# ScalarE's order within a step: copies and activations of the layers first, then the widening of byte blocks

### What is the reference?

```python
edge_index = jnp.stack([src, dst])
x = _layernorm(x + _L0_gnn_ref(x, src, dst, edge_weight, w_self, w_neigh))        # weighted segment sum, two products, row norm
x = _layernorm(x + _L1_gnn_ref(x, edge_index, W1, b1, W2, b2, eps, gamma, beta))  # three GIN layers, see below
x = _layernorm(x + _L2_gnn_ref(x, ..., src, dst))                                 # graph convolution, top-2 mixture of 64 experts, batch norm
x = _layernorm(x + _L3_gnn_ref(x, src, dst, edge_weight, weight, diag, bias))     # weighted segment sum, one product

def _gin_layer(h, src, dst, W1, b1, W2, b2, eps, gamma, beta):
    agg = segment_sum(h[src], dst, num_segments=6250)
    z = (1.0 + eps) * h + agg
    m = relu(z @ W1 + b1) @ W2 + b2
    return relu(_layer_norm(m + h, gamma, beta))
```

### What was edited?

In each step, ScalarE's widening of the two chunks for the next step moves from ahead of the copies out of finished builds and the events of the layers to behind them. No instruction is added or taken away and no semaphore's count changes.

```diff
                     if k == 3 and g == 3:
                         act.wait_ge(s_deg, 2)
-                    for of, e in WIDEN.get((k, g), []):
-                        widen(of, e)
                     for u, n in build_step(k, g):
                         block_copies(u, n)
                     for name, p in events(k, g):
...
                             normalise(k, p)
                         if name == "GT":
                             gate_copy(p)
+                    for of, e in WIDEN.get((k, g), []):
+                        widen(of, e)
                     for b, n in bin_step(k, g):
                         if n == 11:
                             keep_bins(b)
```

### What does the profiler show before the change?

The page is one execution under the profiler, slowest core; times in us unless marked ns, Lnnn a source line. Parts: engine busy times, 40 slices in busy tenths (PEclk is TensorE's granted clock), DMA queues, the critical chain, the costliest instruction groups (busy, mean ns, idle before and its releaser), DMA issues.

```text
span 5331.8 us, 94713 instructions
## 1 busy us (share of the span) xinstructions
PE 4573.0 (86%) x30541; PEld 4023.4 (75%) x30541; DVE 3897.9 (73%) x13997; ACT 2240.0 (42%) x5711; POOL 3533.9 (66%) x3561
## 2 busy tenths in 40 slices
PE   5999997688887998878888799985989967999997
PEld 3878775488886888868888688884888834888885
DVE  6888889298897999959998455557777646555553
ACT  3888886233332333324444233331333313444442
POOL 6776767677775777767777577772333363777776
PEclk9999999899998999979999799997999968999998
DMA  6444444788888888899988988884999943444343
GB/s 162 132 130 123 131 130 136 240 264 268 266 271 306 267 268 265 268 311 288 288 288 280 317 263 261 262 253 150 313 312 312 302 140 96 112 113 113 112 113 99
DMA packets 623132, 1162.87 MB, mean 218 GB/s; under 512 B 111690, under 2 KB 362696, under 8 KB 622348
## 3 DMA queue, kind: packets, MB, share of 16 engines
q0 software_dynamic: 232544, 720.10, 44.7%
q1 hardware_dynamic: 390090, 436.63, 25.0%
HBM read 1044.61 MB, written 113.05 MB: 217 GB/s over the span
## 4 chain that ended last, share of the span: by engine, by line
PE 26%; POOL 20%; DMA 12%; DVE 11%; issue 10%; ACT 0%; SPq 0%; DVEq 0%; POOLq 0%; ACTq 0%
POOL slot_rows L2367 15%; DMA slot_rows<-planes,REC 6%; PE PS L2696 4%; PE PS L2705 4%; PE PS L2528 3%; PE PS L2466 3%; PE PS L2443 3%; POOL ring L2367 3%; DMA plane_rows<-planes 2%; PE PS L2440 2%; PE PS L2488 2%; DVE slot_picks L3045 2%; PE PS L2591 2%; POOL more L2367 1%; DMA ring<-expert_outputs,ring 1%
## 5 line engine op out<-in xcount | busy, mean ns | idle before, releaser
L2367 POOL DMA_INDIRECT slot_rows<-planes,REC x1944 | 1880.7, 967 | 715.4 <-issue 613.3
L2466 PE MATMUL PS<-plane_rows,wide_blocks 128*128 128x256 f32 (+1 forms) x8624 | 1229.4, 295 | 20.5 <-DVE plane_rows L3426 12.1
L2466 PEld LDWEIGHTS PS<-plane_rows,wide_blocks 128*128 128x128 f32 x8624 | 1119.3, 196 | 31.4 <-DVE plane_rows L3426 12.3
L2910 ACT ACTIVATE wide_blocks<-HH 128x512 fp32r<-128x512 uint8 x1232 | 685.6, 574 | 748.8 <-PE PS L2466 697.2
L2440 PE MATMUL PS<-slot_rows,slot_picks 128*128 128x256 f32 (+1 forms) x3888 | 709.6, 303 | 272.6 <-DMA slot_rows<-planes,REC 266.5
L2440 PEld LDWEIGHTS PS<-slot_rows,slot_picks 128*128 128x128 f32 x3888 | 558.4, 197 | 364.2 <-DMA slot_rows<-planes,REC 320.8
L2367 POOL DMA_INDIRECT ring<-in_x,REC x555 | 535.7, 965 | 219.3 <-issue 154.0
L2443 PE MATMUL PS<-ring,pick 128*128 128x256 f32 x2082 | 575.9, 406 | 121.7 <-DMA ring<-in_x,REC 66.4
L2367 POOL DMA_INDIRECT ring<-table,REC x486 | 467.2, 961 | 225.6 <-issue 213.7
L2443 PEld LDWEIGHTS PS<-ring,pick 128*128 128x128 f32 x2082 | 391.2, 199 | 240.3 <-DMA ring<-in_x,REC 85.5
L3045 DVE TENSOR_SCALAR slot_picks<-iotab,REC 128x128 fp32r<-128x128 bf16 x1944 | 448.8, 303 | 73.3 <-PE PS L2440 69.1
(11 more groups left out here) (367 smaller groups left out, 8262.6 us busy)
## 6 DMA issues: line engine op xcount, KB each, us to landing
HH<-in_L_gnn_w SPq DMA_DIRECT2D x240, 512.0 KB, 6.0
HH<-dense_blocks SPq DMA_DIRECT2D x616, 112.0 KB
planes<-HN SPq DMA_DIRECT2D x196, 256.0 KB, 4.5
plane_rows<-planes SPq DMA_DIRECT2D x64, 768.0 KB, 8.4
slot_rows<-planes,REC POOLq DMA_INDIRECT x1944
HS<-planes SPq DMA_DIRECT2D x147, 128.0 KB
dense_blocks<-HH SPq DMA_DIRECT2D x22, 784.0 KB, 3.8
more<-in_L_gnn_b SPq DMA_DIRECT2D x120, 128.0 KB, 7.1
```

The costliest lines, as they stand in the source:

```text
L2367: pool.indirect_dma_start(to, None, planes[k] if dense else tables[k], bass.IndirectOffsetOnAxis(ap=at_rows, axis=0)).then_inc(s_slot[slot ...
L2466: last = mm(bank(5 + n % 2, w), WIDE[:, at_block:at_block + P], plane(m, t, w), start=t == 0 and m == 0, stop=t == NT - 1 and m == 1, skip ...
L2910: fn(WIDE[:, e % XA * XW:e % XA * XW + w], AB[n % QA][:, lo:lo + w], ACT.Copy).then_inc(s_ax, 1)
```

### What were the times without the change?

| | value |
|---|---|
| time, median of 3 (lowest to highest) | 5322.05 us (5320.56 to 5322.59) |
| profiled execution: its own time, its span | 5333.61 us, 5331.8 us |
| TensorE matmul busy | 4573.0 us, 86% |
| TensorE weight load busy (overlaps) | 4023.4 us, 75% |
| VectorE busy | 3897.9 us, 73% |
| GpSimd busy | 3533.9 us, 66% |
| ScalarE busy | 2240.0 us, 42% |
| DMA, mean over the span | 218 GB/s |
| mean granted TensorE clock | 0.938 of full |

### What happened to the run time?

The edit cost 1.2% of the run time.

The kernel with the changed order takes 5393.02 us (median of 6 runs, 5380.78 to 5393.14) against 5322.32 us (5320.56 to 5327.48) for the kernel before: a ratio of 1.0125, 95% interval 1.0112 to 1.0138. It is slower by about 67 to 71 us. The forecast was 160 us slower, with the right sign and more than twice the size; 5393 us lies near the lower end of its range of 5385 to 5590.

What follows compares the result with a forecast made beforehand. The prediction took GpSimd's gathers and TensorE both to be close to the limit in passes 1 to 4. Terms of 120, 50 and 10 us made about 180, less some 20: 160 us slower, 5482 us, range 5385 to 5590.

Steps and rivals of the forecast that it cites:

- No gain from earlier copies: Passes 1 to 4: copies never waited behind the widening, since TensorE releases both; TensorE lost only 6.3 us to the widening.
- The delay per tile: T and H steps: stalls of 1.2 us after a transpose and about 1.4 after the hidden product, 2.6 us a tile.
- TensorE's own step: Passes 1 to 4: TensorE is busy about 3.3 us a step, growing by 0.8 to 4.1 us.
- the gathers' pace of 3.85: Passes 1 to 4: GpSimd's three gathers a step, 1.28 us each, take 3.85 us.
- the 0.25 us of excess: Passes 1 to 3, 162 steps each: TensorE's step exceeds GpSimd's by 0.25 us, giving 120 us.
- such imperfect overlap: Passes 1 to 3: imperfect overlap with waits for gathers and VectorE, 0.1 us a step, gives 50 us.
- 10 for pass 4: Pass 4: one stall of about 1.5 us in three steps, mostly taken by slack, adds 10 us.
- The strongest way out that the forecast named: Ring of gathered rows evens out TensorE's steps, nearly every stall replaces a gather wait: about 5325 us; no-change chance 0.05.

### Why the forecast had the right sign and more than twice the size

**What happened.** The main cause is TensorE's wait for the first of the two chunks of a step. Behind a transpose or a hidden product, ScalarE now first waits for that product, copies its result, and only then widens the chunk that TensorE wants at once. TensorE waited 362.1 us for widened blocks, 330 times, where it had waited 6.5 us. With only this first chunk widened ahead of the copies again, and the second left behind them, the kernel took 5322.78 us, ratio 0.9999 (0.9989 to 1.0009), so nothing else in the change costs anything beyond that interval of 0.1%.

**No gain from earlier copies: right.** The forecast said that the copies had never waited behind the widening, since TensorE's products released them. ScalarE's copies out of the transposes and activations of the hidden layer are still released by TensorE after the change, and ScalarE's idle time before the transposes' copies grew from 453.5 to 812.0 us: it stands idle with a free buffer ahead of it, because its program order holds the widening behind a wait.

**The delay per tile: right.** Forecast were 1.2 us of delay after a transpose and 1.4 us after the hidden product. The starts of the dense products moved by 1.24 and 1.47 us (2.7 us a tile), although the waits that the trace lists are shorter, 0.99 and 1.23 us, because a waiting matmul no longer overlaps the one before. If every tile were delayed, the 147 tiles of passes 1 to 3, with about 1.45 us for each of the 49 of pass 4 (where the starts moved from 0.36 to 1.80 us behind the transposes), would make some 470 us. The trace has the wait directly behind 167 of the 196 transposes and 119 of the 147 hidden products; its 330 waits of 362.1 us, with the 0.24 us that each of them hides, come to about 440 us (an estimate), of which 67 us reached the end.

**TensorE's own step: wrong, and this is the term that failed.** The forecast took TensorE's work in a step to be 3.3 us, from 340.24 busy of 400 us, so that 0.8 us more made it 4.1 against the gathers' pace of 3.85; the 0.25 us of excess in 486 steps were 120 of its 160 us. But the busy time of a TensorE that often waits is more than its work. In this stretch of the kernel before (start, duration, instruction, idle before) the six products of gathered rows are split by a wait:

```profile
1402.25 0.97 PE L2440 MATMUL PS<-slot_rows,slot_picks 128*128 128x256 f32 x4
1403.69 0.50 PE L2440 MATMUL PS<-slot_rows,slot_picks 128*128 128x256 f32 x2 [0.47 <-DMA slot_rows<-planes,REC]
```

and in the kernel after they run in one:

```profile
1402.00 2.01 PE L2466 MATMUL PS<-plane_rows,wide_blocks 128*128 128x256 f32 x14
1403.85 0.87 PE L2440 MATMUL PS<-slot_rows,slot_picks 128*128 128x256 f32 x6
1404.56 0.39 PE L2567 MATMUL PS<-ident,TZ 128*128 128x128 f32 x2
1405.93 1.94 PE L2466 MATMUL PS<-plane_rows,wide_blocks 128*128 128x256 f32 x14 [0.99 <-ACT wide_blocks L2910]
1407.71 0.88 PE L2440 MATMUL PS<-slot_rows,slot_picks 128*128 128x256 f32 x6
1408.43 1.05 PE L2576 MATMUL PS<-TZT,WA 128*128 128x128 f32 x8
1409.32 1.21 PE L2478 MATMUL PS<-HH 128*128 128x130 bf16 x18
1410.72 1.93 PE L2466 MATMUL PS<-plane_rows,wide_blocks 128*128 128x256 f32 x14 [0.18 <-ACT wide_blocks L2910]
1412.48 0.88 PE L2440 MATMUL PS<-slot_rows,slot_picks 128*128 128x256 f32 x6
1413.19 1.02 PE L2591 MATMUL PS<-WA,TM 128*128 128x256 f32 x4
1413.87 1.31 PE L2466 MATMUL PS<-plane_rows,wide_blocks 128*128 128x256 f32 x8
```

Six cost 0.87 us back to back and 0.97 + 0.50 = 1.47 us in two pieces. The same 3888 product records of gathered rows were busy 709.6 us before and 606.7 us after, 103 us less. Most of what went away was not work but the pipeline standing open around waits. A smaller part is the clock, whose mean over passes 1 to 3 was 0.95 of full before and 0.97 after: 0.02 of 709.6 us, some 14 us by estimate. From the lines of the kernel after, TensorE's own work without the new delays is 2.69 us in a T step (1402.00 to 1405.93 less 1.24), 3.39 in an H step (1405.93 to 1409.32), 3.15 in an L step (1410.72 to 1413.87), 9.23 us a tile, and 2.56 us in the 15 steps of 162 that have none of them: (49 x 9.23 + 15 x 2.56) / 162 = 3.03 us a step. Two rows bear this out, busy us in the 162 steps of pass 1 (TensorE's matmuls first, then its weight loads, then VectorE, ScalarE and GpSimd; at the end the mean granted clock, DMA share and GB/s): the kernel before, and the kernel before with about the same delay made by added products on TensorE itself.

```profile
1048.00:1671.50 623.50, 531.76 (x4014) 496.34 (x4015) 535.19 (x1684) 221.34 (x547) 470.62 (x483) 0.97 0.88 276
1044.50:1682.80 638.30, 618.98 (x5166) 608.47 (x5167) 531.69 (x1677) 220.14 (x544) 472.47 (x482) 0.99 0.86 268
```

In the first the matmuls read 531.76 / 162 = 3.28 us a step and the weight loads 496.34 / 162 = 3.06. (The 400 us of the forecast take in the break between passes 1 and 2 as well.) In the second TensorE hardly waits: 618.98 / 162 = 3.82 us a step, and without the 49 x 2.65 / 162 = 0.80 us added that leaves 3.02. With the delays of the change, at most 49 x 2.71 / 162 = 0.82 us a step, TensorE stands at 3.85 us at most: at the pace of the gathers, not 0.25 us above it. The Trainium skill, "Perfetto Trace Analysis", section "Identifying the Most-Contended Engine", says that TensorE's matmul busy share is not a good measure of how near it is to its limit, and to take the share of peak FLOP/s and the busy share of the weight loads. For the weight loads this trace agrees, by 3.06 against 3.28 us a step. The page's reason is that pipelined instructions look smaller; here the pipelined six, 0.87 us, are near the work, and the six with a wait between them, 1.47 us, read too large.

**Why it still cost 67 us.** The last transposes' copies of passes 1, 2 and 3 show how the loss grew. Kernel before, then after (start, duration, instruction, idle before):

```profile
1677.74 0.39 ACT L2797 ACTIVATE TZT<-PS 128x256 f32<-128x256 f32 x1 [8.62 <-PE PS L2567]
2327.41 0.39 ACT L2797 ACTIVATE TZT<-PS 128x256 f32<-128x256 f32 x1 [10.75 <-PE PS L2567]
2984.47 0.39 ACT L2797 ACTIVATE TZT<-PS 128x256 f32<-128x256 f32 x1 [2.92 <-PE PS L2567]
```

```profile
1694.39 0.38 ACT L2797 ACTIVATE TZT<-PS 128x256 f32<-128x256 f32 x1 [5.68 <-PE PS L2567]
2377.41 0.38 ACT L2797 ACTIVATE TZT<-PS 128x256 f32<-128x256 f32 x1 [9.85 <-PE PS L2567]
3047.74 0.38 ACT L2797 ACTIVATE TZT<-PS 128x256 f32<-128x256 f32 x1 [2.13 <-PE PS L2567]
```

The kernel after is behind by 17, 50 and 63 us: pass 1 lost 17, pass 2 lost 33, pass 3 lost 13. Pass 4 lost some 8: its last product of gathered rows ends at 3620.9 us before and at 3692.2 after, 71.3 us later. (Behind pass 4 these two executions differ by 10 us the other way, so that their spans differ by 60.9 us.) Pass 2 is the one that carries a histogram in 147 of its steps, six small products that take 0.17 us from start to start, which puts TensorE's step at about 4.0 us, clear of the 3.85; 0.15 us in 162 steps is 24 of the 33 us. That the rest of it, and the 13 to 17 us in passes 1 and 3, come from steps with further work and from waits that no longer even out is argued, not tested. The forecast had 50 us for such imperfect overlap in passes 1 to 3 and 10 for pass 4, against 63 and 8 measured; no run shows the overlap alone, so that these come near may be luck.

**A knee, not a share.** The cost against the delay put on TensorE, in all. The delays are estimates: of the widening, the listed waits and 0.24 us for each; of the added work, what it took in every tile.

| what delays TensorE | delay, us (estimate) | cost (ratio less 1, times the time before), us |
|---|---|---|
| widening behind the activations in H steps only | 210 | 9 |
| widening behind the copies in T steps only | 235 | 11 |
| the change | 441 | 67 |
| the order before, TensorE given as much more work | 454 | 66 |
| the order before, TensorE given more than that | 770 | 332 |

Up to about 235 us nearly nothing is paid, 9 and 11 us; the step from 454 to 770 us of delay is paid by 266 of 316 us, 84%. Each delay is paid by what it pushes past the gathers' pace: with the two smaller halves of the change the products still waited 166.4 and 121.8 us for gathered rows, with both 67.7 us. The forecast had this mechanism and put the knee too low, by the 0.27 us a step between 3.3 and 3.03 that it read as work.

**What gave the delay back.** Across passes 1 to 4 TensorE's waits for widened blocks grew by about 355 us; waits for gathered rows fell by 199 (266.5 to 67.7), waits for VectorE's operand by 31 (61.0 to 29.6), and the matmuls' busy time by 53 (4573.0 to 4520.4). The sum is some 72 us, near the 71.3 by which pass 4 ends later. A part of the 53 us is the clock: over the steps of pass 3 its mean was 0.93 of full before and 0.97 after, over pass 2 0.96 and 0.98. As the clock was higher in the slower kernel, it is no cause of the loss. The strongest way out that the forecast named, that nearly every stall replaces a wait for gathers, held for 199 of the 355 us, 56%; with the other two terms 283 us came back, 80%.

### What carries over to other kernels?

An engine that runs in program order should do what others need at once before it enters a wait for their latest product; here one 0.6 us operation behind such a wait stopped TensorE for 1.2 to 1.5 us, and putting half of the moved work back removed all of the cost. Before costing a delay on TensorE, find its own step length from a stretch without waits, or from the busy time of its weight loads, and compare that with the pace of whoever sets the step: well below that pace a delay was nearly free here (9 and 11 us of 210 and 235), at it a part was paid (67 of 441), above it most (266 of 316 more). To tell who pays, delay the waiting engine by repetitions of its own work of the same length; the cost then has to come out the same.

### What did the runs show of the hardware that was not expected?

A 128x128 product of float32 with float32 stands as two records and took 0.22 us (14 more took 3.12 us), while a transpose stands as one record and took 0.11 us (14 more took 1.53 us). TensorE's mean granted clock did not fall with added work: over the profiled executions it was 0.938 of full in the kernel before, 0.946 after the change, and 0.954 and 0.957 in the two kernels with added products, whose TensorE was busy 90% and 91% of the span.
